# Partition order with the image innermost, and two element-wise jobs that change engines

**Profile.** How to read it: one execution, slowest core, us unless ns; L and a number is a source line. 1 busy time by engine, 2 the same in 40 slices (tenths; PEclk the granted TensorE clock), 3 DMA queues, 4 the chain that set the end, 5 groups by cost and what they waited for, 6 DMA issues and landing times.

```text
span 4742.1 us, 94466 instructions
## 1 busy us (share of the span) xinstructions
PE 3240.4 (68%) x35984; PEld 2650.9 (56%) x35984; DVE 2525.0 (53%) x4242; ACT 1527.4 (32%) x2545; POOL 1328.4 (28%) x954
## 2 busy tenths in 40 slices
PE   6999999999999995663545445545345454445455
PEld 5888888888888884442434334434344343334344
DVE  6777777777777766753434343424244343424243
ACT  2121121212121212543434344434244343434343
POOL 4656665665666562000101000000001010001010
PEclk9999999999999997775768777777677687777687
DMA  4020201102020004862111121111121111211110
GB/s 107 21 54 18 56 24 51 51 24 57 19 56 19 20 21 187 340 232 72 45 45 45 45 75 48 41 49 41 51 70 46 43 47 43 77 48 41 49 41 37
DMA packets 125421, 290.86 MB, mean 61 GB/s; under 512 B 21825, under 2 KB 57922, under 8 KB 124098
## 3 DMA queue, kind: packets, MB, share of 16 engines
q1 hardware_dynamic: 105666, 237.72, 15.0%
q10 hardware_dynamic: 18432, 33.56, 1.9%
q0 software_dynamic: 1152, 17.30, 0.9%
HBM read 202.82 MB, written 85.74 MB: 61 GB/s over the span
## 4 chain that ended last, share of the span: by engine, by line
issue 21%; SPq 12%; DMA 11%; PE 4%; DVE 2%; POOL 2%; ACT 1%; POOLq 0%; DVEq 0%; ACTq 0%
DMA yq<-y 7%; SPq L1040 6%; SPq L1032 5%; DMA out<-res 4%; PE cps L1366 2%; PE tps L1341 2%; POOL res L1137 1%; SPq L1064 1%; POOL xnq L1123 1%; DVE res L1268 1%; DVE xnq L1250 1%; ACT xnq L1166 1%; DVE res L1271 0%; ACT xt L1193 0%; DVE r_lo L1257 0%
## 5 line engine op out<-in xcount | busy, mean ns | idle before, releaser
L463 DVE SCALAR_TENSOR_TENSOR prod<-filt,bf,xn 128x512 f32<-128x512 f32 x1024 | 760.4, 748 | 407.8 <-PE filt L525 400.0
L1366 PE MATMUL cps<-cols,xt 126*32 126x48 f32 x22528 | 350.8, 219 | 852.6 <-DVE res L1271 837.4
L525 PE MATMUL filt<-x_hi,wf_hi 128*128 128x512 f32 x2304 | 904.3, 392 | 4.2 <-POOL x_lo L221 4.2
L525 PE MATMUL filt<-x_hi,wf_lo 128*128 128x512 f32 x2304 | 905.8, 393 | 0.2 <-issue 0.2
L525 PE MATMUL filt<-x_lo,wf_hi 128*128 128x512 f32 x2304 | 898.7, 390 | 0.0
L1366 PEld LDWEIGHTS cps<-cols,xt 126*32 126x32 f32 x22528 | 309.3, 117 | 906.3 <-issue 892.7
L1341 PE MATMUL tps<-ident,xnq 128*126 128x128 f32 x2816 | 507.7, 336 | 339.5 <-ACT xt L1193 181.6
L1238 DVE SCALAR_TENSOR_TENSOR xq<-yq,ynu,xq 128x1152 f32<-128x1152 f32 x64 | 97.1, 1519 | 1201.7 <-DMA yq<-y 1201.7
L1193 ACT ACTIVATE xt<-tps 126x512 f32<-126x512 f32 x704 | 398.2, 594 | 944.8 <-PE tps L1341 943.6
L1341 PEld LDWEIGHTS tps<-ident,xnq 128*126 128x126 f32 x2816 | 395.6, 172 | 417.0 <-ACT xt L1193 284.0
L1123 POOL TENSOR_TENSOR xnq<-xnq,msk 64x56 f32<-64x56 f32 x352 | 106.0, 301 | 1629.2 <-PE tps L1341 1622.7
(11 more groups left out here) (135 smaller groups left out, 3651.5 us busy)
## 6 DMA issues: line engine op xcount, KB each, us to landing
xn<-x SPq DMA_DIRECT2D x32, 1024.0 KB, 12.2
y<-ybuf ACTq DMA_DIRECT2D x128, 256.0 KB, 2.0
ys<-y SPq DMA_DIRECT2D x32, 1024.0 KB, 9.6
xs<-x SPq DMA_DIRECT2D x32, 1024.0 KB, 15.2
r<-rb POOLq DMA_DIRECT2D x8, 2112.0 KB, 12.1
r_lo<-r SPq DMA_DIRECT2D x64, 264.0 KB, 5.4
out<-res SPq DMA_DIRECT2D x128, 120.0 KB
xq<-x SPq DMA_DIRECT2D x64, 168.0 KB
```

Of the source, the lines that this page charges most:

```text
L463: dve.scalar_tensor_tensor(prod[:, t, k, :].rearrange("p (h w) -> p h w", w=W), filt[:, (t * K0 + k) % RING, :].rearrange("p (h w) -> p h ...
L525: last = pe.matmul(dst, w(t), v(t), start=(n == 0), stop=(n == len(terms) - 1))
L1366: last = pe.matmul(rows_of(c % 2)[PCH * q:PCH * q + PCH, :, :, BC * m:BC * m + BC], xt[:, c % RING_T, m, PCH * q:PCH * q + PCH], cols2[:, ...
```

**Timings so far.**

| what | value |
|---|---|
| median of three runs | 4744.0 us (4738.61 to 4746.98) |
| the profiled execution, its span | 4744.99 us, 4742.1 us |
| busy: TensorE matmul, VectorE, ScalarE, GpSimd | 68%, 53%, 32%, 28% of the span |
| granted TensorE clock, mean | 0.837 |
| DMA traffic | 290.86 MB, mean 61 GB/s |
| waits of 2200 to 4700 us: DVE at `add_y` for y's transfers | 1158.0 us in 60 waits |
| the same: TensorE's products for DVE's additions | 836.7 us in 91 waits |
| the same: GpSimd's `begin` for the stores | 681.3 us in 62 waits |

**Computes.**

```python
x = x + _L0_conv_ref(_gn(x), ...)      # layer 0: y, batch-normalised, is added to x
x = x + _L1_conv_ref(_gn(x), ...)      # layer 1

def _L1_conv_ref(x, w1, b1, gamma, beta, run_mean, run_var, w2, b2):
...
    r = jnp.einsum('bchw,oc->bohw', x, w1) + b1[None, :, None, None]
...
    r = jax.nn.relu(r)
    wm = jnp.einsum('bchw,oc->bohw', r, w2) + b2[None, :, None, None]
    wm = wm.reshape(b, G, 1, K * K, h, w)
    xu = _unfold(x, K).reshape(b, G, GC, K * K, h, w)
    out = (wm * xu + eps).sum(axis=3)
    return out.reshape(b, c, h, w)
```

**Modification.** The order of a quarter's 32 partitions changes from image outermost, channel inner, to channel outermost, image inner (`s c` becomes `c s`). So each transfer of x, y and out has 16 channels as its outermost dimension, each with two images. The constants that depend on the order follow: the masks of the two images are read by parity from the identity, and the selection matrix is loaded in one transfer and spread by four ScalarE operations in place of eight transfers. `wrap` moves from GpSimd to DVE; `add_y` moves from DVE, where it was one operation a half, to GpSimd, where it is a multiplication and an addition a half. DVE writes the next unit's norm coefficients after tap 16 and not after tap 20.

```diff
+def by_parity(a):
+    at = a["identity"][0:1, 0:1]
+    return bass.AP(at.tensor, at.offset, [[0, P // 2], [P, 2], [1, 2]])
...
-                for n in range(P // GC):
-                    g = n // (P // GC // 2)
-                    sp.dma_start(sel[:, :, GC * n:GC * n + GC], a["select"][:, :, GC * g:GC * g + GC]).then_inc(vec_in, 16)
-                sp.dma_start(gsel1[:, :], a["group_masks"]).then_inc(vec_in, 16)
+                sp.dma_start(sel_raw[:, :, :], a["select"]).then_inc(vec_in, 16)
+                sp.dma_start(gsel1[:, :], by_parity(a)).then_inc(vec_in, 16)
...
+                act.wait_ge(vec_in, 80)
+                for n in range(4):
+                    act.activation(sel[:, :, 32 * n:32 * n + 32].rearrange("p n (c s) -> p n c s", s=2),
+                                   sel_raw[:, :, GC * (n // 2):GC * (n // 2) + GC].rearrange("p n (c s) -> p n c s", s=1)
+                                   .to_broadcast([P, 4, GC, 2]), ACT.Identity).then_inc(sel_done, 1)
...
-        return dram.rearrange("(t s) (a g c) h w -> t a g s c (h w)", s=2, g=2, c=GC)[t, p, g]
+        return dram.rearrange("(t s) (a g c) h w -> t a g c s (h w)", s=2, g=2, c=GC)[t, p, g]
...
-        NEXT_NORM = 20
+        NEXT_NORM = 16
...
             def _(pool):
-                def wrap(u, c):
-
-                    if c == 0:
-
-                        pool.wait_ge(res_begun, 2 * u + 2)
-                    pool.wait_ge(xn_dve, 2 * u + (1 if BR * c + PR <= SPLIT else 2))
-                    if c > 0:
-
-                        pool.wait_ge(t_ready, u * TG + 2 * c)
-                    at = PC * BR * c
-                    end = xnq[64:P, :, at + PATCH:at + PATCH + K1]
-                    pool.tensor_tensor(xnq[64:P, :, at:at + K1], end, msk[64:P, 0:1, 0:1].to_broadcast([64, NBC, K1]),
-                                       ALU.mult).then_inc(wrapped, 1)
+                def add_y(u, h):
+
+                    pool.wait_ge(norm_here, u + 1)
+                    pool.wait_ge(yq_in[h], u * (16 * QUARTERS) + 16 * QUARTERS)
+                    r0, r1 = HALVES[h]
+                    pool.tensor_tensor(yq[:, r0:r1, :], yq[:, r0:r1, :],
+                                       ynu[:, 0:1].rearrange("p (a b) -> p a b", a=1).to_broadcast([P, r1 - r0, W]),
+                                       ALU.mult).then_inc(y_scaled, 1)
+                    pool.wait_ge(y_scaled, 2 * u + (h + 1))
+                    pool.wait_ge(xq_in[h], u * (16 * QUARTERS) + 16 * QUARTERS)
+                    pool.tensor_tensor(xq[:, r0:r1, :], xq[:, r0:r1, :], yq[:, r0:r1, :], ALU.add).then_inc(x1_half, 1)
...
-                    positive(pool, wrapped, u * HB)
...
-                def unit(u, after):
-                    for c in range(HB):
-                        wrap(u, c)
-                    if after:
-                        begin(0, u + 1)
-
...
+                for h in range(2):
+                    add_y(0, h)
                 begin(0, 0)
-                with pool.Fori(0, UNITS - 1) as u:
-                    unit(u, True)
-                unit(UNITS - 1, False)
+                with pool.Fori(1, UNITS) as u:
+                    for h in range(2):
+                        add_y(u, h)
+                    begin(0, u)
...
-                def add_y(u, h):
-
-                    dve.wait_ge(xq_in[h], u * (16 * QUARTERS) + 16 * QUARTERS)
-                    dve.wait_ge(yq_in[h], u * (16 * QUARTERS) + 16 * QUARTERS)
-                    dve.wait_ge(norm_here, u + 1)
-                    r0, r1 = HALVES[h]
-                    v = xq[:, r0:r1, :]
-                    dve.scalar_tensor_tensor(v, yq[:, r0:r1, :], ynu[:, 0:1], v, op0=ALU.mult,
-                                             op1=ALU.add).then_inc(x1_half, 1)
+                def wrap(u, c):
+
+                    if c > 0:
+
+                        dve.wait_ge(t_ready, u * TG + 2 * c)
+                    if c == 0 or BR * (c - 1) + PR <= SPLIT < BR * c + PR:
+                        dve.wait_ge(xn_dve, 2 * u + (1 if c == 0 else 2))
+                    at = PC * BR * c
+                    dve.tensor_copy(xnq[64:P, :, at:at + K1], xnq[64:P, :, at + PATCH:at + PATCH + K1]).then_inc(wrapped, 1)
...
-                    if after:
-                        for h in range(2):
-                            add_y(u + 1, h)
+                    for c in range(RING_T):
+                        wrap(u, c)
                     k = 0
                     for c in range(HB):
                         add_products(u, c)
+                        if c + RING_T < HB:
+                            wrap(u, c + RING_T)
...
                 norm(0, 0)
-                for h in range(2):
-                    add_y(0, h)
```

More of the change, by code:

```diff
@@ L603, in layer1_features @@
         gsel1 = sb("gsel1", [P, 2])
+        sel_raw = sb("sel_raw", [P, 4, P])
         ones = sb("ones", [1, 2, W2_LEN])
@@ L627, in layer1_features @@
         vec_in, w2_in = sem("vec_in"), sem("w2_in")
-        w2_mixed, ones_set, rows_out = sem("w2_mixed"), sem("ones_set"), sem("rows_out")
+        sel_done, w2_mixed, ones_set, rows_out = sem("sel_done"), sem("w2_mixed"), sem("ones_set"), sem("rows_out")
         xy_in = [sem(f"xy_in{n}") for n in range(PIECES)]
@@ L764, in _ @@
                 b1, gamma1, beta1, rmean, rvar = (cols[:, n:n + 1] for n in range(4, 9))
-                dve.wait_ge(vec_in, 192)
+                dve.wait_ge(vec_in, 80)
                 for t in range(CT):
@@ L867, in _ @@
             def _(pe):
-                pe.wait_ge(vec_in, 192)
+                pe.wait_ge(vec_in, 80)
                 pe.wait_ge(ynt_here, 2)
+                pe.wait_ge(sel_done, 4)
                 for p in range(PAIRS):
@@ L963, in layer1_involution @@
         norm_here, xn_act, xn_dve, res_begun = sem("norm_here"), sem("xn_act"), sem("xn_dve"), sem("res_begun")
-        wrapped = sem("wrapped")
+        wrapped, y_scaled = sem("wrapped"), sem("y_scaled")
         t_ready, t_copied = sem("t_ready"), sem("t_copied")
@@ L1091, in _ @@
                 sp.dma_start(ident[:, :], a["identity"]).then_inc(const_in, 16)
-                sp.dma_start(gsel[:, :], a["group_masks"]).then_inc(const_in, 16)
+                sp.dma_start(gsel[:, :], by_parity(a)).then_inc(const_in, 16)
                 for g in range(2):
@@ L1149, in _ @@
                 pool.memset(xnq[:, :, :], 0.0).then_inc(pads, 1)
+                pool.wait_ge(pads, 3)
+                for h in range(2):
+                    add_y(0, h)
                 begin(0, 0)
-                with pool.Fori(0, UNITS - 1) as u:
-                    unit(u, True)
-                unit(UNITS - 1, False)
+                with pool.Fori(1, UNITS) as u:
+                    for h in range(2):
+                        add_y(u, h)
+                    begin(0, u)
             @block.scalar
```

**Outcome.** Faster: a run takes 19.1% less time than it did.

The changed kernel takes 3833.03 us (3830.00 to 3848.41, four runs) against 4745.36 us before: ratio 0.8086, 95% interval 0.8062 to 0.8110. The profiled execution took 3830.00 us, its span is 3828.1 us.

A forecast was written before the change was run, and what follows sets the result against it. It took loading the next unit's x and y, on about two DMA engines, to bound the involution's units. 4744 less 1054 (34 us in 31 units) and about 20 us for the clock gave 3670 us, range 3560 to 3810.

The forecast's parts named there:

- a DMA share of 0.15 at 54 GB/s in the stall: Involution, 30 us with TensorE almost idle: transfers lie on about two DMA engines; 16 channels outermost should spread them.
- 1,074 were summed: Whole kernel: 34 us less in 31 units is 1,054 us, plus about 20 us for a higher TensorE clock.
- The two waits that were to go: Involution unit: the product loop's 30.1 us for DVE and DVE's 4.6 us at the norm go, 79 to 44.3 us.
- Four y transfers: Involution loads: the 11 us that four y transfers hold the queue should become about 4.
- the patch-closing moves come to DVE, short and hidden behind TensorE's work in the loop: Involution product loop: DVE takes over these moves, with no time added for them in the sum.
- fit into 44 us: Involution unit: GpSimd's two passes per half, about 2.1 us each, some 9 us more a unit, fit with slack.
- 34 was forecast: Involution: each unit gets 34 us shorter, from 79 to 45 us, counted in 31 units.
- Forecast were 45: Involution unit: 44.3 us left without the two waits, plus 0.7 us for a remaining wait at the earlier norm.
- The strongest way to the other side: Involution: transfers do not spread, GpSimd's passes add about 3.3 us in 31 units: some 4850 us; chance of slower 0.04.
- The chance of 0.95 on faster: Whole kernel: chances given were faster 0.95, same 0.01, slower 0.04.

**Why the prediction was wrong.**

**The main cause of the result: the transfers of x, y and out, which lay on two DMA engines, are spread over all sixteen.** Shown by the partition order alone, which takes the kernel from 4746.9 to 3657.4 us, more than the whole change does, and by the engine moves without it, which give 4480.1 us with the DMA share at 0.13 over the whole of the unit looked at (a unit is one of the involution's 32 steps). The prediction read this from a DMA share of 0.15 at 54 GB/s in the stall beside 0.84 at 326 GB/s in another stage; that step was right. After the change the share is 0.58 at 178 GB/s while loads are queued. The Trainium skill, "DMA: Bandwidth & Descriptors", section "Why a DMA increments its semaphore by 16 and not by 1", states the rule: a transfer is split over the largest number of engines, up to 16, that divides the slowest dimensions of both sides; two images outermost give two, 16 channels give 16. The traces agree: before, the share is 0.13 and two packets are under way in 95% of the time of a unit's loads; after, most often sixteen are.

**The size was off.** Forecast were 3670 us, with 3560 to 3810; measured were 3833.0. The fall is 912 us where 1,074 were summed. The two waits that were to go did go: the product loop's 30.1 us for DVE, which sat waiting for y, and DVE's 4.6 us at the copy of the next unit's norm coefficients. Four y transfers, which held the queue 11.4 us and were to hold it about 4, hold it 2.5 us.

**The step that failed: "the patch-closing moves come to DVE, short and hidden behind TensorE's work in the loop", with GpSimd's passes that "fit into 44 us".** The patch-closing moves are the short copies (`wrap`) that each group of transposes needs; GpSimd's passes are the scaling of y and its addition to x (`add_y`). The prediction priced the copies at nothing and asked of each engine only whether it had the time. In place of nothing, the copies cost 198 us beside those passes. Three points were missing.

- Six of a unit's eleven copies are not in the product loop. The transposes ahead of it go copy, transpose, copy, transpose, and there TensorE waits for the copies. GpSimd's passes fall into this very stretch, as the loads now land there.
- A copy on DVE does not end before such a pass does: 2.65, 2.13 and 0.98 us in place of 0.19 in the unit looked at, together 5.2 us more, each ending with the pass. Over the kernel the 352 copies average 526 ns. With the copy written as a sum over one element, in the same place, they average 209 ns and the kernel takes 3635.4 us: 198 us come back. The mean unit is then 33.5 us shorter than before, where 34 was forecast. That the 198 us are more than the 163 by which the forecast was missed comes from the start of the involution, some 34 us earlier in that kernel, which the forecast did not count.
- Behind the waits TensorE loses clock. After waits of 3.50 us and, between the groups, 2.30 and 1.14 us, four groups of eight transposes take 1.96 us each at a granted clock of 0.50, the lower of its two levels (1.2 and 2.4 GHz), against 1.09 us with the short copies. For the four that is 3.5 us more. With the 5.2 us of the copies it makes 8.7 us, the difference between 16.0 us of transposes and 7.3. This unit is dearer than the mean: over the kernel the 198 us are 6.2 a unit, where TensorE's waits for the copies fall by 114 us and its transposes by 91.

The sum of the unit looked at then closes, in three parts: from its first tap eviction (the first line here, `cols`) to its first patch-closing copy (`xnq`), from there to its first product (`cps`), and from there to the next unit's first eviction. The lines are of the kernel before, whose next unit begins at 3387.53 us.

```profile
3308.73 11.69 DVE L1281 TENSOR_SCALAR cols<-aps,own,b2u 126x352 f32<-126x352 f32 x21 [0.28 <-PE aps L1353]
...
3325.06 0.28 POOL L1123 TENSOR_TENSOR xnq<-xnq,msk 64x56 f32<-64x56 f32 x1 [0.16 <-POOL res L1137]
...
3335.60 0.92 PE L1366 MATMUL cps<-cols,xt 126*32 126x48 f32 x64
```

| part of the unit, us | before, less its two waits | after |
|---|---|---|
| to the first copy | 16.3 - 4.6 = 11.7 | 13.7 |
| to the first product | 10.5 | 16.0 |
| to the next unit | 51.9 - 30.1 = 21.8 | 22.3 |
| together | 44.0 | 52.0 |

Forecast were 45. The first part grows by 2.0 us, since the first copy now stands in DVE's order behind all taps. The second grows by 5.5 and not by 8.7, since the unit before had slow transposes too: behind a wait of 4.1 us, three of its five groups took 1.80 to 1.97 us.

In the loop a second DVE operation is held the same way: one pair of the moves that write the next unit's normalised patches lasts 2.89 us, not 1.37, beside GpSimd's pass that begins `res` (1.79 us). This one remains with the copy in its other form (2.91 us there); what it costs was not tried by itself.

The 37 us by which the first unit starts earlier were not in the sum; that they made the miss smaller was luck. The strongest way to the other side that was named, transfers that do not spread, did not come. The chance of 0.95 on faster was sound, since the transfers, on which it rested, were read rightly; the range was too narrow on the upper side, since it held no term for two engines that block each other.

The Trainium skill, "SBUF — State Buffer", section "Who interferes with whom", bears on this: DVE copies and tensor_scalar operations can run in a mode that takes the pair of ports which DVE shares with GpSimd, the second to come waits for the whole instruction of the first, and tensor_reduce on trn2 never takes that pair. The measurements agree at both points: the copy of 0.19 us that lasts 2.65 us, until the pass ends, and the sum over one element that takes 0.21 us beside such a pass. The Trainium skill also says there that a DVE operation with two inputs in SBUF contends with GpSimd's reads; with the partition order alone changed, GpSimd's copy of 0.28 us lasts 1.49 us beside DVE's x plus scaled y.

**So the two engine moves, with the norm's earlier place, are a loss on top of the new order and a gain on the old one.** On the old order they save 267 us, since DVE no longer stops for y; on the new order, where y has landed in time, they cost 176 us (3657.4 to 3833.0). With the copy in the form that does not block they are worth 22 us (3657.4 to 3635.4), and the intervals of those two kernels' ratios (0.7695 to 0.7721, 0.7648 to 0.7673) do not overlap. The moves and the norm's place were not measured one by one.

**What to carry to other kernels.**

- A DMA share that stays at one low value while transfers are queued is a sign that few engines work: here 0.13 was two of sixteen. Look then at the outermost dimension of the transfer's two sides, before moving work away from those who wait for it.
- Before work goes to an engine because it has time, look at what will run beside it. For DVE and GpSimd, price a short operation at the length of the other engine's operation that it can meet (here 2.6 us for 0.19), and ask who waits for it; a form of the same operation that does not block can be all that is needed.
- Moves that pay with a slow transfer (267 us here) can cost with a fast one (176 us): measure the parts of a change alone.

**What the runs showed of the hardware.**

- A DVE copy of 64x56 elements takes 0.19 us alone and up to 2.65 us beside a GpSimd operation on two tensors, to whose end it waits; the sum over one element of the same operands takes 0.21 us beside the same operation. It goes the other way round too: GpSimd's copy of 0.28 us, begun 0.07 us behind DVE's addition of 1.42 us, took 1.49 us. DVE's tap evictions, which read PSUM, showed no such delay (637 ns in the mean after, 642 before; in the unit looked at seven took 3.96 us while GpSimd scaled y, and the 17 ahead of them 9.61 us).
- Waits of 1 to 3.5 us between short groups of transposes went with a granted clock of 0.61 in that stretch, 0.50 in its last 10 us; without them it was 1.00, and eight transposes took 1.09 us and not 1.96.
- Transfers with two images outermost had two packets under way in 95% of the time and moved 52 GB/s while queued; with 16 channels outermost most often sixteen were under way, at 178 GB/s.
